# First experts of a two-layer kernel: the order in which the splits of h and of the next rows are made

**Profile.** How to read it: one execution, slowest core, us unless ns; L and a number is a source line. 1 busy time by engine, 2 the same in 40 slices (tenths; PEclk the granted TensorE clock), 3 DMA queues, 4 the chain that set the end, 5 groups by cost and what they waited for, 6 DMA issues and landing times. The chain is left out here.

```text
span 2928.3 us, 49032 instructions
## 1 busy us (share of the span) xinstructions
PE 2390.2 (82%) x11148; PEld 1800.7 (61%) x11149; DVE 1504.3 (51%) x2976; ACT 1180.8 (40%) x2092; POOL 1224.0 (42%) x1158
## 2 busy tenths in 40 slices
PE   5532777777777774499999999999999998589997
PEld 3321666666666663366666666666666665478997
DVE  5651333333333333566666666666666665443675
ACT  4321433443443342344444444444444443232554
POOL 1773232232323233244444444444444444056665
PEclk7755999999999897699999999999999999589999
DMA  3677666666666665200000000000000000425885
GB/s 125 239 279 273 137 137 143 143 140 135 146 136 138 139 136 128 106 15 15 1 15 15 15 15 15 15 15 15 15 15 15 15 1 11 181 58 135 243 245 135
DMA packets 132222, 285.38 MB, mean 97 GB/s; under 512 B 35216, under 2 KB 39696, under 8 KB 129936
## 3 DMA queue, kind: packets, MB, share of 16 engines
q0 software_dynamic: 43360, 101.25, 17.1%
q1 hardware_dynamic: 80112, 143.75, 14.9%
q10 hardware_dynamic: 8640, 39.33, 3.9%
HBM read 168.82 MB, written 115.43 MB: 97 GB/s over the span
## 5 line engine op out<-in xcount | busy, mean ns | idle before, releaser
L1508 POOL TENSOR_TENSOR X<-X,s_pT 128x512 f32<-128x512 f32 x256 | 323.1, 1304 | 518.7 <-ACT s_pT L1551 518.7
L766 POOL DMA_INDIRECT sum_a<-e_y,e_sidx x146 | 229.3, 1571 | 605.0 <-ACT e_y L813 426.0
L871 DVE TENSOR_TENSOR e_x_lo<-e_xt,e_x_hi 128x512 f32 (+1 forms) x147 | 101.7, 692 | 493.7 <-ACT e_x_hi L803 493.7
L813 ACT ACTIVATE e_y<-e_dn,e_meta 128x512 f32 (+1 forms) x146 | 100.4, 688 | 346.1 <-PE e_dn L942 346.1
L1712 PE MATMUL s_b<-s_pT,kv 128*128 128x512 f32 x512 | 230.2, 592 | 0.0
L938 PE MATMUL e_dn<-e_dw,e_hT_hi 128*128 x146 | 73.8, 505 | 187.5 <-DVE e_hT_lo L877 178.9
L927 PE MATMUL e_gu<-e_gw,e_x_hi 128*128 (+1 forms) x584 | 222.4, 381 | 1.0
L1613 DVE TENSOR_REDUCE s_top<-s_a 128x1 f32<-128x512 f32 x256 | 159.0, 684 | 102.2 <-PE s_a L1688 102.2
L928 PE MATMUL e_gu<-e_gw,e_x_hi 128*128 (+1 forms) x584 | 205.6, 352 | 0.0
L929 PE MATMUL e_gu<-e_gw,e_x_lo 128*128 (+1 forms) x584 | 203.8, 349 | 0.0
L1669 PE MATMUL s_a<-s_q,s_wqr 128*128 128x512 f32 x384 | 175.5, 592 | 3.2 <-DVE s_q L1590 1.8
(11 more groups left out here) (362 smaller groups left out, 6637.3 us busy)
## 6 DMA issues: line engine op xcount, KB each, us to landing
e_x<-slots SPq DMA_DIRECT2D x147, 256.0 KB, 2.5
f_raw_gu<-in_gu_b SPq DMA_DIRECT2D x17, 1408.0 KB, 6.3
e_raw_gu<-in_gu_a ACTq DMA_DIRECT2D x30, 768.0 KB, 5.2
e_raw_dn<-in_dn_a ACTq DMA_DIRECT2D x30, 512.0 KB, 3.3
f_raw_dn<-in_dn_b SPq DMA_DIRECT2D x17, 768.0 KB, 9.5
slots<-a_pad SPq DMA_DIRECT2D x33, 280.0 KB, 5.2
t_acc<-sum_a SPq DMA_DIRECT2D x8, 1024.0 KB
s_raw<-in_heads SPq DMA_DIRECT2D x16, 512.0 KB
```

Of the source, the lines that this page charges most:

```text
L766: pool.indirect_dma_start(out=accs[s], out_offset=bass.IndirectOffsetOnAxis(ap=sidx[:, s:s + 1], axis=0), in_=y[:, s, :], in_offset=None, ...
L1508: pool.tensor_tensor(rows, rows, y[:, j, :], ALU.add).then_inc(x_r, 1)
```

**Starting point.**

- median of 3 runs: 2933.28 us (2930.81 to 2936.02)
- profiled execution, own time: 2929.99 us
- its span: 2928.3 us
- granted TensorE clock, mean of the span: 0.911
- TensorE busy: 2390.2 us (82%)
- VectorE busy: 1504.3 us (51%)
- ScalarE busy: 1180.8 us (40%)
- GpSimd busy: 1224.0 us (42%)
- low part of h, first and last start: 283.3 and 1133.6 us

**Reference program.**

```python
w0 = jax.lax.ragged_dot(sorted_inputs, gate_proj, group_sizes)   # 512 -> 192
w1 = jax.lax.ragged_dot(sorted_inputs, up_proj, group_sizes)     # 512 -> 192
inter = jax.nn.silu(w0) * w1
expert_out = jax.lax.ragged_dot(inter, down_proj, group_sizes)   # 192 -> 512
unsorted = jnp.take(expert_out, jnp.argsort(sort_idx), axis=0)
output = jnp.einsum('BKE,BK->BE', unsorted.reshape(T, TOP_K, D), routing_weights)
```

**Patch.** In `tile` of ScalarE and of VectorE the high and low part of h(g-1) are now made ahead of those of x(g+1). In TensorE's `down` the wait for the low part of h comes behind the waits for the down weights' low part and for the result taken out of PSUM.

```diff
@@ ScalarE
                 def tile(g, e, owner, own=None, nxt=None):
-                    keep_x(g + 1)
                     if owner is not None:
                         keep_h(g - 1)
+                    keep_x(g + 1)
                     if nxt:
                         split(*nxt, 0)
@@ VectorE
                 def tile(g, begun, own=None, nxt=None):
-                    low_x(g + 1)
                     if begun:
                         low_h(g - 1)
+                    low_x(g + 1)
                     if nxt:
                         split(*nxt, 0)
@@ TensorE
                 def down(g, e):
-                    until(pe, hlo_r, g + 1)
                     until(pe, dnlo_r, e + 1)
                     if not isinstance(g, int) or g > 0:
                         until(pe, y_r, g)
+                    until(pe, hlo_r, g + 1)
```

**After the run.** The edit saved 4.1% of the run time.

| | before | after |
|---|---|---|
| median | 2933.26 us | 2812.51 us (2810.5 to 2814.23) |
| ratio, 95% interval | | 0.9588 [0.9571, 0.9604] |
| span of the profiled execution | 2928.3 us | 2808.4 us |
| granted clock, mean of the span | 0.911 | 0.929 |
| result of the first and of the last tile out of PSUM, start | 286.2, 1137.1 us | 286.2, 1014.8 us |

The kernel became 120.8 us faster, 2.5 us beyond the low end of the range given. All of it lies in the first experts: from the start of the first result taken out of PSUM to the start of the last they took 850.9 us before and take 728.6 us, 122.3 us less; the rest of the span is 2.4 us longer.

What follows compares the result with a forecast made beforehand. The handoff of h, not TensorE's own work, was taken to bound tiles of the first experts. 113 tiles times 0.83 to 1.03 us, 94 to 116 us, against 15 us, were said to leave about 97 us: 2836 us, range 2815 to 2862.

Steps and rivals of the forecast that it cites:

- The handoff of h bounds the tile: First experts, ahead of the down projection: TensorE's 187.5 us idle, 181.4 for h's low part, bounds tiles, not TensorE's own work.
- Only the 113 tiles that waited for the low part of h count; the other 33 gain nothing: First experts: the gain was counted only over the 113 of 146 tiles idle for h's low part, 181.4 us.
- 0.83 to 1.03 us in each of the 113: Gain per waiting tile ahead of the down projection: 0.83 us (94 us in all) to 1.03, nearly the whole idle (116 us).
- The sum: First experts: 113 tiles times 0.83 or 1.03 us, 94 or 116 us, with 15 us against it, leaving about 97 us.
- The clock may take gain back in a denser stage: First experts: a lower TensorE clock could take the gain back, about 2935 us; chances: same 0.03, slower 0.03.
- The scatter-adds and loads of rows may take gain back: Needed once a tile in the first experts, they could take the gain back, about 2935 us; chances: same 0.03, slower 0.03.
- The low part of h ends 0.83 us earlier: Plain tile, VectorE: with h split first, its low part should end near 616.16 instead of 616.99, 0.83 us earlier.
- Waiting for h last saves up to 0.2 us: TensorE's three waits ahead of the down projection: h last saves up to 0.2 of 0.74 us, an estimate.
- The down projection can start as soon as the last up matmul ends: Plain tile, TensorE: the down projection could start from about 616.67 instead of 617.73, after the last up matmul.
- 15 us back where VectorE's product h becomes the last wait: Tiles also splitting the next expert's weights: with TensorE earlier, VectorE's product h can become the last wait, 15 us against the gain.

**Why the direction was right and the size fell short.**

The main cause of the measured 121 us: each tile's down projection waited for the low part of h, and with h split ahead of the next rows this low part is ready about 1 us earlier in the tile: in the median tile 0.32 us after the end of the last up matmul before, 0.78 us ahead of it after. With the order of the splits alone, and TensorE's waits as before, the kernel took 2816.4 us, against 2933 before and 2812.5 with the whole change. That much the prediction had. It gave 2836 us, 97 us of gain, and was 24 us short. Its steps:

- *The handoff of h bounds the tile.* Right. Idle ahead of the down projection fell from 187.5 to 120.3 us.
- *Only the 113 tiles that waited for the low part of h count; the other 33 gain nothing.* This is the step that failed. Most of those others did not wait because TensorE's clock was at its lower level in them (1.2 instead of 2.4 GHz): 35 tiles of the kernel before touched that level, and 32 of them ended with no idle put down to h. They took 5.89 us on average; after the change no tile touched the level, and the same 35 took 5.08 us. That is 28 us, forecast as nothing.
- *0.83 to 1.03 us in each of the 113.* The size of the sum is about right, not its distribution. The other 110 tiles gave 93 us, against 97 forecast: the 31 first tiles of an expert went from 6.45 to 5.10 us, 1.35 us each, and the 79 others from 5.61 to 4.97, 0.64 each. That 113 times 0.83 is 94 us is partly luck: one plain tile was taken for all, and two errors cancel.
- *The sum.* It does not add up as written: 94 or 116 us less 15 are 79 or 101 us, not 97.
- *The clock may take gain back in a denser stage.* The prediction named this as a way to no gain. The reverse happened: the granted clock of the stage went from 0.93 to 1.00. With six idle-filling transposes per tile in the kernel before and the handoff left alone, it went to 1.00 as well and the kernel took 2912.7 us, 21 us less. The trace puts 23 us of that on the 35 tiles, which took 5.24 us, and nothing on the others. So some 21 of the 121 us can be had by the clock alone; the other 100 came with the earlier start of the down projection. The Trainium skill, page "TensorE: Matmul & The Clock Gate", section "HAM oscillation — how this bites in real kernels", says that waits between groups of matmuls throw the engine back to its lower clock and that in its example this is paid again at each group. This case's traces agree that the idle does it, with 0.93 where TensorE idled 188 us in the stage and 1.00 where it idled 120 us or was kept busy; but only 35 of 145 tiles were hit, and no idle ahead of a down projection was longer than 2.6 us.
- *The scatter-adds and loads of rows may take gain back.* They did not: in the changed kernel no wait of TensorE in the stage is put down to them, nor to the low part of x, which is now made later.
- *The low part of h ends 0.83 us earlier.* Slightly low: in a plain tile (one without splits of weights) the stretch from ScalarE's first split to its end went from 1.94 to 0.95 us, and against the last up matmul it moved by 1.1 us.
- *Waiting for h last saves up to 0.2 us.* Too small as a step: where h ended last it went from 0.75 to about 0.36 us. With the wait alone moved the kernel took 2869.3 us, 65 us faster. But beside the new order of splits it brought only some 4 us, within the noise.
- *The down projection can start as soon as the last up matmul ends.* Too good by about 0.48 us in one tile of each pass of TensorE's loop, which handles two, and by 1.17 us in the one that opens it. In the trace it is TensorE's own list that runs up to the down projection: the loads of the experts' numbers (0.30 us each), the loop's branch (0.2 us), and the waits for other signals, which are not free when met. Two more of these waits, each with a semaphore increment, made the changed kernel 33.5 us slower, 2846 us. This is now the floor of most tiles. That is also why the moved wait hardly counts on top, and why one more copy ahead of h's high part, which made the low part some 0.3 us later, cost only 7.5 to 11 us: most tiles have that much slack.
- *15 us back where VectorE's product h becomes the last wait.* It did not happen: in the changed kernel TensorE waited 0.5 us, once, for h, as it had before.

The two errors that mattered, nothing for the tiles at the lower clock and 15 us put against the gain without need, point the same way; this floor of 0.48 to 1.17 us pointed the other and hid part of them. Not settled: how the time of TensorE's own list divides between the loads, the branch and the waits. Only added waits were tried, not removed ones.

**What to carry to other kernels.**

Where one engine's product is needed soon and another's later, let the engines serve first the one that the busiest engine waits for; it can be read from which wait ends last and from how far the other's reader is away. Before counting tiles without idle time as tiles without gain, look at their granted clock: a slow engine hides the wait that made it slow. And do not add up two repairs of one wait: here the splits alone brought 118 us, the moved wait alone 65, and both together 121.

**What the runs showed of the hardware that was not expected.**

- More work made the kernel faster: six 128x128 transposes into a spare bank, 0.82 us a tile ahead of a wait, took 21 us off the whole, all of it in tiles that had touched the lower clock.
- A wait long met, with the semaphore increment behind it, is not free in TensorE's list: 33.5 us for two in each of 145 tiles, about 0.12 us each. Two such waits behind the one that ends last made the step from the low part's end to the matmul 0.75 instead of about 0.36 us.
- With the handoff out of the way, what is left ahead of the down projection follows TensorE's own loop: 0.48 us in one tile of a pass and 1.17 us in the other.
